# A transformer block on one core: inverse roots by a power on GpSimd, the way from attention to FFN one head longer, and router steps with one operand in PSUM

## The chip, the cores and the metric

The kernel runs on one core of one Trainium2 chip. The metric is the device time of one launch in microseconds, from the first instruction of the program to its last.

## What is computed

For eight batches of 512 tokens with 128 features (float32), one block: adaptive layer norm, attention with 16 heads of 64, a gated residual, a second adaptive layer norm, a mixture of experts (16 experts, 4 chosen per token in 2 of 4 groups, plus a shared one), a gated residual.

```python
h = _layernorm(x) * (1 + ca) + sa
x = x + ga * attn(h)
h = _layernorm(x) * (1 + cb) + sb
x = x + gb * ffn(h)

# attn: q and k divided by their norms, logits clamped by tanh
x = x * rsqrt(mean(x ** 2) + eps) * w
q = q / max(norm(q), 1e-12) * (gamma_q + 1) * 8
sim = tanh(q @ k.T / 50) * 50 * 64 ** -0.5
out = softmax(sim) @ v @ Wo

# ffn: router, then every expert weighted by combine (0 where it is not chosen)
scores = sigmoid(x @ router.T); sc = scores + e_bias
group_scores = sum of the two largest sc in each group of 4
masked = sc where the group is one of the 2 best, else 0
idx = top_k(masked, 4); w = scores[idx] / (sum + 1e-20) * 2.5
out = sum_e combine_e * down_e(silu(gate_e(x)) * up_e(x)) + shared(x)
```

## The kernel before

Tokens lie in tiles of 128 partitions, four to a batch (NT = 4). The program is a software pipeline that a hand has written out: each engine has one function `slot(b, h)` for head h of batch b, and `run` calls it for b = -1 to 8 with 16 heads each (a hardware loop for batches 2 to 5, the rest unrolled, the last two cut short). All engines walk the same slots, each in its own fixed order, and wait for each other on counting semaphores; nothing reorders them.

In slot (b, h) these stages run side by side:
- attention of head h + 1: the scores S on TensorE (PE), tanh and exp on ScalarE (ACT) into pr, the upper half-precision part ph = pr on GpSimd (POOL, L438), the rest pl = pr - ph on VectorE (DVE, L1019), then for head h the product with V (PE, L628 to L630), the reciprocal of the sums (L1030) and the scaled output O_sb (L1032);
- projections some heads ahead: q and k of step h + 12, their squares on POOL (sq, L427) and sums on DVE (ss, L990), the factor gamma (L431), the product of q, k with their inverse norms hn on POOL (L457) for step h + 7, and its split into two half-precision parts (L462, L466);
- for the batch before, the second norm and the FFN: nine tiles of 128 hidden features, one a head from head FFN0 = 6 on, each with tanh on ACT (L572) and four products on DVE (L1047, L1053), the weighting hj (L1015) and the down product on PE (L852).

Inverse square roots are made on DVE by `inverse_root` (L916 to L924): a shift, a subtraction and three of Newton's iterations with three instructions each, eleven in all, spread over the places p = 0 to 7 of a slot by tables (L1106, L1109, L1111). They are needed for the norms of q and k once a group of four heads (h = 0, 4, 8, 12, on nx of 128x32, with the tokens' 4 columns 128x36), for the first norm and the RMS norm (h = 0 and 4), and for the second norm (LN2, h = 3, 128x4). The result is copied to hn (L1115).

The way from attention to the FFN: in head 2 the attention's output projection ends and is scaled (L1168), in head 3 DVE adds the residual (L1174), takes the moments and the root and standardizes the tokens into xh (L939) at the end of the slot; in head 4 PE transposes xh (L599), ACT applies the modulation (aux, L539), PE makes the router's logits (L826) and ACT their exp (L558); in head 5 and 6 DVE runs the router's fourteen steps (`route`, L1211 to L1277), and the FFN's tiles begin in head 6.

The router's steps are instructions on tiles of 128x64 elements or less, and both operands lie in SBUF (ex, sco, scb, g1, gs, bt, eq, cmb).

## Time and profile before

| | |
|---|---|
| median of 3 runs | 1410.51 us (1410.26 to 1415.96) |
| span of the profiled execution | 1408.9 us |
| mean granted TensorE clock | 0.91 of full speed |
| the three runs | 1415.96, 1410.26, 1410.51 us |

The profiled execution is told by its span, from the first to the last instruction that the profiler recorded; it lies 1.6 us below the median of the runs. In the profile an engine's busy time is what its instructions took, waits inside an instruction for a port of the memory included; the time in which it stood before an instruction is told apart, with what ended it. PE is TensorE, PEld its weight loads, DVE VectorE, ACT ScalarE, POOL GpSimd. L1019 is line 1019 of the kernel before.

### The profile page before, as it was taken

What the parts mean: (1) busy time and instruction counts of PE and PEld (TensorE: products, weight loads), DVE (VectorE), ACT (ScalarE), POOL (GpSimd) and SP (SyncE); (2) the same over time, 40 slices, a digit from 0 to 9 for tenths busy, and PEclk for the clock granted to TensorE, in tenths of its full rate; (3) what the DMA queues carried; (4) which work ended last, traced back from release to release, by engine and by line L of the source; (5) the groups of instructions that cost most, each with busy time, mean ns of one, the idle gap of its engine ahead of it and who ended that gap; (6) DMA issues with size and microseconds to landing.
All of it is one profiled execution on the core that took longest, in us unless ns stands there. A gap on an engine that the chain in (4) does not pass through costs nothing. (4 is left out here: it accounts for less than half of the span.)

```text
span 1408.9 us, 29317 instructions
## 1 busy us (share of the span) xinstructions
PE 1053.4 (75%) x10662; PEld 745.3 (53%) x10662; DVE 1156.9 (82%) x2125; ACT 859.5 (61%) x1172; POOL 990.1 (70%) x773
## 2 busy tenths in 40 slices
PE   3567778578786887778786778868877688777867
PEld 2444455466555664556554565546645466455544
DVE  5877789998789878998879987998879888688656
ACT  1477886556765766667656667657655576566621
POOL 2687888758986778778777688867778667775210
PEclk9989999889998999999998999989988899889988
DMA  4010001000010001000010000100010000000000
GB/s 166 5 34 16 16 17 31 16 1 17 16 39 16 17 12 30 16 16 17 17 40 16 2 16 19 39 16 17 3 30 16 16 16 17 19 13 16 16 16 7
DMA packets 19675, 30.43 MB, mean 22 GB/s; under 512 B 2112, under 2 KB 14400, under 8 KB 19392
## 3 DMA queue, kind: packets, MB, share of 16 engines
q1 hardware_dynamic: 19520, 28.40, 7.3%
q8 instruction: 92, 1.51, 0.5%
q14 instruction: 63, 0.52, 0.1%
HBM read 9.52 MB, written 2.10 MB: 8 GB/s over the span
## 5 line engine op out<-in xcount | busy, mean ns | idle before, releaser
L438 POOL TENSOR_SCALAR ph<-pr 128x2048 f16<-128x2048 f32 x128 | 248.2, 1939 | 260.1 <-ACT pr L489 259.8
L1019 DVE TENSOR_TENSOR pl<-pr,ph 128x2048 f16<-128x2048 f32 x128 | 316.7, 2474 | 4.2 <-POOL ph L438 4.2
L489 ACT ACTIVATE pr<-pr 128x1024 f32<-128x1024 f32 x256 | 270.4, 1057 | 0.0
L480 ACT ACTIVATE pr<-S 128x1024 f32<-128x1024 f32 x256 | 261.3, 1024 | 4.5 <-DVE pl L1019 4.5
L628 PE MATMUL O<-Vh,ph 128*128 128x65 f16 x2048 | 224.0, 203 | 3.3 <-DVE O_sb L1032 3.3
L629 PE MATMUL O<-Vl,ph 128*128 128x64 f16 x2048 | 223.0, 201 | 0.0
L630 PE MATMUL O<-Vh,pl 128*128 128x65 f16 x2048 | 222.7, 202 | 0.0
L466 POOL TENSOR_TENSOR qks<-qk,qks 128x512 f16<-128x512 f32 x128 | 210.2, 1642 | 10.7
L613 PE MATMUL S<-QK 128*128 128x512 f16 x512 | 206.9, 404 | 1.7 <-DMA KS<-QK 1.7
L614 PE MATMUL S<-QK,KS 128*128 128x512 f16 x512 | 204.3, 399 | 0.0
L628 PEld LDWEIGHTS O<-Vh,ph 128*128 128x128 f16 x2048 | 199.9, 103 | 7.8 <-DVE pl L1019 4.3
L629 PEld LDWEIGHTS O<-Vl,ph 128*128 128x128 f16 x2048 | 201.3, 104 | 4.8 <-issue 1.4
L499 ACT ACTIVATE QK<-M 128x1024 f16<-128x1024 f16 x128 | 130.9, 1023 | 118.1 <-PE M L647 115.7
L630 PEld LDWEIGHTS O<-Vh,pl 128*128 128x128 f16 x2048 | 200.7, 103 | 0.0
L457 POOL TENSOR_TENSOR qk<-qk,hn 128x512 f32<-128x512 f32 x128 | 140.1, 1095 | 13.8 <-DVE hn L1115 13.3
L462 POOL TENSOR_SCALAR qks<-qk 128x512 f16<-128x512 f32 x128 | 130.3, 1018 | 25.3 <-POOL qk L457 19.4
L427 POOL TENSOR_TENSOR sq<-qk 128x512 f32<-128x512 f32 x101 | 135.9, 1345 | 9.8 <-DVE ss L990 9.8
L572 ACT ACTIVATE xh<-M 128x256 f32<-128x256 f32 x126 | 48.4, 384 | 150.8 <-PE M L592 145.5
L647 PE MATMUL M<-ident,qks 128*128 128x128 f16 x1024 | 83.8, 228 | 65.8 <-DVE Vl L1001 52.4
L990 DVE TENSOR_REDUCE ss<-sq 128x8 f32<-128x512 f32 x128 | 87.0, 680 | 55.0 <-POOL sq L427 52.4
L431 POOL TENSOR_TENSOR qk<-qk,gam 128x256 f32<-128x256 f32 x128 | 110.3, 862 | 22.5 <-ACT sq L513 7.4
L647 PEld LDWEIGHTS M<-ident,qks 128*128 128x128 f16 x1024 | 67.5, 103 | 85.9 <-issue 56.4
(202 smaller groups left out, 2475.4 us busy)
## 6 DMA issues: line engine op xcount, KB each, us to landing
KS<-QK SPq DMA_DIRECT2D x64, 256.0 KB, 3.6
x_in<-in_x SPq DMA_DIRECT2D x8, 256.0 KB, 2.9
x<-in_x SPq DMA_DIRECT2D x8, 256.0 KB, 3.5
out<-hb SPq DMA_DIRECT2D x8, 256.0 KB, 2.6
pr<-in_wqkv SPq DMA_DIRECT2D x1, 1536.0 KB, 7.0
OT<-in_wg SPq DMA_DIRECT2D x1, 576.0 KB, 10.9
OT<-in_wu SPq DMA_DIRECT2D x1, 576.0 KB, 11.8
wd_sb<-in_wd SPq DMA_DIRECT2D x1, 576.0 KB, 12.8
```

Source lines behind the costliest of these rows:

```text
L438: nc.gpsimd.tensor_scalar(ph[:, h % 2].rearrange("p a q -> p (a q)"), pr[:, h % 2].rearrange("p a q -> p (a q)"), 1.0, 0.0, ALU.mult, ALU. ...
L457: nc.gpsimd.tensor_tensor(v, v, hn[:, t * 2 * GH:(t + 1) * 2 * GH].unsqueeze(2) .to_broadcast((P, 2 * GH, DH)), ALU.mult).then_inc(qn_d, 1)
L466: nc.gpsimd.tensor_tensor(qks[:, (h + 7) % 2, :, 1, :], qk[:, par, t].rearrange("p r (h d) -> p (r h) d", d=DH), qks[:, (h + 7) % 2, :, 0, ...
L480: nc.scalar.activation(pr[:, k, 2 * u:2 * u + 2, :], S[u][:], ACT.Tanh, scale=QSCALE * QSCALE / SOFTCLAMP).then_inc(tanh_d, 1)
L489: nc.scalar.activation(half, half, ACT.Exp, scale=SOFTCLAMP * DH ** -0.5).then_inc(exp_d, 1)
L613: mm(S[u][:, a, :], QK[:, 1, r, ks], QK[:, 0, r, :], start=True, stop=False)
L614: last = mm(S[u][:, a, :], KS[:, r, ks], QK[:, 0, r, :], start=False, stop=True)
L628: mm(o, ph[:, k % 2, t, qs], Vh[:, t, k, :], start=(t == 0), stop=False)
L629: mm(o[:, 0:DH], ph[:, k % 2, t, qs], Vl[:, t, k, :], start=False, stop=False)
L630: last = mm(o, pl[:, k % 2, t, qs], Vh[:, t, k, :], start=False, stop=(t == NT - 1))
L647: last = nc.tensor.transpose(T16[:, n, :], qks[:, (h + 5) % 2, n].rearrange("p a d -> p (a d)"), ident16[:])
L1019: V.tensor_tensor(pl[:, h % 2], pr[:, h % 2], ph[:, h % 2], ALU.subtract).then_inc(plo_rdy, 1)
```

## The change

Three things change.
- **The power.** `inverse_root`, its tables and the copy to hn are gone. DVE writes nx as before and signals it; at the end of its slot in heads 0, 4, 8 and 12 POOL computes hn = nx ** half, element by element, with half filled with -0.5 (128x36, 128x32 or 128x4), and in head 3 the same for LN2. DVE's standardizing reads hn, and waits for the power in head 1 (first norm) and at the end of head 3 (second norm).
- **The chain.** FFN0 goes from 6 to 7. PE's transposes of xh go from the middle of head 4 to behind its values; ACT's modulation and the logits go to head 5, the router's steps to heads 6 and 7, the tiles to heads 7 to 15, the last down product and the FFN output's scaling to head 0 of the next batch, its transposes to head 1 (now through the bank ACC), and the attention's output projection to heads 1 and 2.
- **The router.** One operand of nearly each step lies in PSUM, in the bank ACC, which is free then; two intermediate results are written twice, once to each memory. Four shifted additions of the running sum become one scan instruction.

```diff
-FFN0 = 6
-VEC_STEPS = 147
+FFN0 = 7
+VEC_STEPS = 86
...
+        n2x, n2t = ACC[:, 0:NT], ACC[:, NT:2 * NT]
+        sco_p, scb_p, gs_p, eq_p = quiet(0, NT, E), quiet(64, NT, E), quiet(128, NT, NG), quiet(144, NT * NG, NG)
+        tie_p, run_p, add_p, cmb_p, sum_p = (quiet(208, NT, E), quiet(272, NT, E), quiet(336, NT, E),
+                                             quiet(400, NT, E), ACC[:, 464:464 + NT])
...
+                    powers(b, h)
+
+                def powers(b, h):
+
+                    norms = h % GH == 0 and live(b, h, 8)
+                    tokens = h in (0, 4) and batch(b + 1)
+                    if norms or tokens:
+                        cols = slice(0 if norms else NW, NW + NT if tokens else NW)
+                        hold(pool, nx_rdy, GROUPS * b + GROUPS + h // GH + 1)
+                        nc.gpsimd.tensor_tensor(hn[:, cols], nx[:, cols], half[:, cols], ALU.pow).then_inc(hn_rdy, 1)
+                    if h == 3 and batch(b - 1):
+                        pool.wait_ge(n2_rdy, b)
+                        nc.gpsimd.tensor_tensor(hn[:, NW + NT:], nx[:, NW + NT:], half[:, NW + NT:],
+                                                ALU.pow).then_inc(n2_pow, 1)
...
+                    if h == 5 and batch(c):
+
+                        act.wait_ge(x2_ps, b)
+                        nc.scalar.activation(h2T[:], M7[:], ACT.Identity, scale=modC[:, 4:5],
+                                             bias=modC[:, 3:4]).then_inc(h2_rdy, 1)
...
-                    if h == 4 and batch(c):
-
-                        act.wait_ge(x2_ps, b)
-                        nc.scalar.activation(h2T[:], M7[:], ACT.Identity, scale=modC[:, 4:5],
-                                             bias=modC[:, 3:4]).then_inc(h2_rdy, 1)
...
+                    if h == 0 and batch(b - 2) and not (isinstance(b, int) and b > NB):
+                        down(b - 1, NJ - 1)
+                    if h == 1 and batch(b - 2):
+
+                        pe.wait_ge(yT_rdy, b - 1)
+                        transpose4(ACC, lambda t: aT[:, t * P:(t + 1) * P]).then_inc(y_ps, 1)
...
-                        output_projection(b, 6, PAIRS)
+                        output_projection(b, 4, PAIRS)
...
-                    if h == 4 and batch(c):
-
-                        pe.wait_ge(x1_rdy, NT * b)
-                        if live(b, h, -4):
-                            pe.wait_ge(ot_rdy, PAIRS * b + 1)
-                        transpose4(M7, lambda t: xh[:, t, :]).then_inc(x2_ps, 1)
+                    if h == 5 and batch(c):
+
+                        if first(c):
+                            pe.wait_ge(ld_wr, 16)
+                        pe.wait_ge(h2_rdy, b)
+                        for t in range(NT):
+                            last = mm(ACC[:, t * E:(t + 1) * E], h2T[:, t * P:(t + 1) * P], wr_sb[:],
+                                      start=True, stop=True)
...
-                    if h == 0 and batch(b - 2):
-
-                        pe.wait_ge(yT_rdy, b - 1)
-                        if live(b, h, -3):
-                            pe.wait_ge(ot_rdy, PAIRS * b - 1)
-                        transpose4(M7, lambda t: aT[:, t * P:(t + 1) * P]).then_inc(y_ps, 1)
                     if not batch(c):
                         return
-                    if h == 0:
+                    if h == 1:
                         if first(c):
                             pe.wait_ge(ld_wo, 16)
-                        output_projection(b, 0, 3)
-                    if h == 1:
-                        output_projection(b, 3, 6)
+                        if batch(b - 2):
+                            pe.wait_ge(out_rdy, b - 1)
+                        output_projection(b, 0, 4)
                     if h == 2:
 
                         pe.wait_ge(aT_rdy, b)
                         transpose4(ACC, lambda t: aT[:, t * P:(t + 1) * P]).then_inc(at_ps, 1)
                     if h == 4:
 
-                        if first(c):
-                            pe.wait_ge(ld_wr, 16)
-                        pe.wait_ge(h2_rdy, b)
-                        for t in range(NT):
-                            last = mm(ACC[:, t * E:(t + 1) * E], h2T[:, t * P:(t + 1) * P], wr_sb[:],
-                                      start=True, stop=True)
-                        last.then_inc(lg_ps, 1)
+                        pe.wait_ge(x1_rdy, NT * b)
+                        if live(b, h, -4):
+                            pe.wait_ge(ot_rdy, PAIRS * b + 1)
+                        transpose4(M7, lambda t: xh[:, t, :]).then_inc(x2_ps, 1)
...
-                def inverse_root(cols, steps):
...
-                    if norms or tokens:
-
-
-                        cols = slice(0 if norms else NW, NW + NT if tokens else NW)
-                        if p == 1 and h == 0:
-                            settled()
-                        if p == 1 and norms:
+                    if (norms or tokens) and p == 1:
+
+                        if norms:
                             par = ((h + 8) // GH) % 2
                             dve.wait_ge(ss_rdy, HEADS * b + h + 8 + GH)
-                            done(settled().tensor_tensor(nx[:, 0:NW].rearrange("p (t n) -> p t n", n=2 * GH),
-                                                         ss[:, par], clamp[:].unsqueeze(2).to_broadcast((P, NT, 2 * GH)), ALU.max))
-                        if h in (0, 4):
-                            inverse_root(cols, ((), (0, 1, 2), (3, 4, 5), (6,), (7,), (8,), (9,), (10,))[p])
+                            hold(dve, hn_rdy, GROUPS * b + GROUPS + h // GH)
+                            settled().tensor_tensor(nx[:, 0:NW].rearrange("p (t n) -> p t n", n=2 * GH),
+                                                    ss[:, par], clamp[:].unsqueeze(2).to_broadcast((P, NT, 2 * GH)),
+                                                    ALU.max).then_inc(nx_rdy, 1)
                         else:
-
-                            inverse_root(cols, ((), (0, 1, 2), (3, 4, 5), (6,), (7,), (), (), ())[p])
-                    if h in (9, 13) and p == 1 and live(b, h, 7):
-                        inverse_root(slice(0, NW), (8, 9, 10))
-                    if norms and h in (0, 4) and p == 7 or h in (9, 13) and live(b, h, 7) and p == 2:
-                        if live(b, h - h % GH, 7):
-                            dve.wait_ge(qn_d, HEADS * b + h - h % GH + 8)
-                        settled().tensor_copy(hn[:], ny[:, 0:NW]).then_inc(hn_rdy, 1)
+                            settled()
+                            dve.sem_inc(nx_rdy, 1)
...
-                        if h == 0 and p == 2:
+                        if h == 0 and p == 5:
                             dve.wait_ge(dn_ps, NJ * (b - 1))
                             V.tensor_scalar(aT[:], ACC[:], modC[:, 5:6], None, ALU.mult).then_inc(yT_rdy, 1)
-                        if h == 1 and p == 1:
+                        if h == 1 and p == 2:
                             dve.wait_ge(y_ps, b - 1)
                             dve.wait_ge(stored, 16 * (b - 1))
-                            V.tensor_tensor(o_sb.rearrange("p t d -> p (t d)"), M7[:],
+                            V.tensor_tensor(o_sb.rearrange("p t d -> p (t d)"), ACC[:],
                                             x1[:].rearrange("p t d -> p (t d)"), ALU.add).then_inc(out_rdy, 1)
...
-                        places = ((), (0, 1), (2, 3), (), (4,), (5, 6, 7), (8, 9), ())
-                        inverse_root(LN2, places[p])
                         if p == 7:
-                            inverse_root(LN2, (10,))
-                            settled()
+                            dve.wait_ge(n2_pow, b)
                             for t in range(NT):
                                 standardize(x1, LN2, t, x1_rdy)
-                    if h == 5:
+                    if h == FFN0 - 1:
...
-                        done(V.tensor_tensor(g1[:, :, 0:3], v[:, :, 0:3], v[:, :, 1:4], ALU.add))
-                        done(V.tensor_tensor(g1[:, :, 3:5], v[:, :, 0:2], v[:, :, 2:4], ALU.add))
-                        done(V.tensor_tensor(g1[:, :, 5], v[:, :, 0], v[:, :, 3], ALU.add))
+                        done(V.tensor_tensor(g1[:, :, 0:3], v[:, :, 0:3], w[:, :, 1:4], ALU.add))
+                        done(V.tensor_tensor(g1[:, :, 3:5], v[:, :, 0:2], w[:, :, 2:4], ALU.add))
+                        done(V.tensor_tensor(g1[:, :, 5], v[:, :, 0], w[:, :, 3], ALU.add))
...
                         done(V.tensor_reduce(need[:], sel[:], AX_X, ALU.add))
-                        done(V.tensor_tensor(runs[0][:, :, now], tie[:, :, now], tie[:, :, E - 1:2 * E - 1], ALU.add))
-                        done(settled().tensor_tensor(runs[1][:, :, now], runs[0][:, :, now],
-                                                     runs[0][:, :, E - 2:2 * E - 2], ALU.add))
-                    if step == 7:
-                        done(settled().tensor_tensor(runs[0][:, :, now], runs[1][:, :, now],
-                                                     runs[1][:, :, E - 4:2 * E - 4], ALU.add))
+                        done(V.tensor_tensor_scan(run_p.rearrange("p t e -> p (t e)"),
+                                                  seg[:].rearrange("p t e -> p (t e)"),
+                                                  tie_p.rearrange("p t e -> p (t e)"), 0.0, ALU.mult, ALU.add))
```

The places at which the order moves, first DVE in batch 6 from behind the sums of head 3 to the pl of head 4, in the kernel before (xh is the standardized tile, nt_ and ny belong to Newton's steps):

```order
L1019 TENSOR_TENSOR pl<-pr,ph 128x2048 [waits phi_d]
L920 SCALAR_TENSOR_TENSOR nt_<-ny 128x4 [waits vec]
L922 TENSOR_TENSOR nt_<-nt_,nx 128x4 [waits vec]
L924 SCALAR_TENSOR_TENSOR ny<-nt_,ny 128x4 [waits vec]
L1030 RECIPROCAL rd<-O 128x4 [waits ot_ps,o_rdy,o_ps]
L920 SCALAR_TENSOR_TENSOR nt_<-ny 128x4 [waits vec]
L922 TENSOR_TENSOR nt_<-nt_,nx 128x4 [waits vec]
L1032 TENSOR_TENSOR O_sb<-O,rd 128x4x64 [waits vec]
L924 SCALAR_TENSOR_TENSOR ny<-nt_,ny 128x4 [waits vec]
L939 TENSOR_SCALAR xh<-x,mv,ny 128x128 [waits vec]
```

and in the changed kernel, up to the next pl:

```order
L1027 TENSOR_TENSOR pl<-pr,ph 128x2048 [waits phi_d]
L1038 RECIPROCAL rd<-O 128x4 [waits ot_ps,o_rdy,o_ps]
L1040 TENSOR_TENSOR O_sb<-O,rd 128x4x64 [waits vec]
L947 TENSOR_SCALAR xh<-x,mv,hn 128x128 [waits n2_pow]
L947 TENSOR_SCALAR xh<-x,mv,hn 128x128 x3
L998 TENSOR_REDUCE ss<-sq 128x8 [waits sq_d,ms_rdy]
L1108 TENSOR_TENSOR nx<-ss,clamp 128x32 [waits vec,hn_rdy,ss_rdy]
L1009 SCALAR_TENSOR_TENSOR Vl<-M,rV,Vh 128x256 [waits v_ev]
L1027 TENSOR_TENSOR pl<-pr,ph 128x2048 [waits phi_d]
```

The six steps of LN2 behind pl are gone, and a wait for the power stands ahead of the first standardized tile; the eleven steps on 128x36 that followed L1103 in head 4 are gone too.

POOL in the loop's batch, from the end of head 3 to the end of head 4, in the changed kernel; before, the same rows stand there without L492 and L489:

```order
L477 TENSOR_TENSOR qks<-qk,qks 128x8x64 [waits qhi_d]
L492 TENSOR_TENSOR hn<-nx,half 128x4 [waits n2_rdy]
L438 TENSOR_TENSOR sq<-qk 128x512 [waits qk_ev,ss_rdy]
L441 REGISTER_ALU
L442 TENSOR_TENSOR qk<-qk,gam 128x256 [waits sq_d]
L372 ISA
L449 TENSOR_SCALAR ph<-pr 128x2048 [waits exp_d,o_ps]
L468 TENSOR_TENSOR qk<-qk,hn 128x512 [waits kg_d,hn_rdy]
L473 TENSOR_SCALAR qks<-qk 128x8x64 [waits qn_d,t_ps]
L477 TENSOR_TENSOR qks<-qk,qks 128x8x64 [waits qhi_d]
L489 TENSOR_TENSOR hn<-nx,half 128x36 [waits nx_rdy]
```

The two powers stand between the last part of q and k of one head and the squares of the next, ahead of ph.

PE in batch 6, head 4, before:

```order
L590 MATMUL M<-wqkv_sb,hV 128x256 [waits qk_ev]
L591 MATMUL M<-wqkv_sb,hV 128x256
L592 MATMUL M<-wqkv_sb,hV 128x256
L599 MATMUL M<-ident,xh 128x128 [waits ot_rdy,x1_rdy]
L599 MATMUL M<-ident,xh 128x128 x3
L628 MATMUL O<-Vh,ph 128x65 [waits o_rdy,v_evac,plo_rdy]
```

and in the changed kernel, where the values' last matmul is the first row:

```order
L655 MATMUL O<-Vh,pl 128x65
L624 MATMUL M<-ident,xh 128x128 [waits ot_rdy,x1_rdy]
L624 MATMUL M<-ident,xh 128x128 x3
L672 MATMUL M<-ident,qks 128x128 [waits v_evac,qlo_rdy]
L672 MATMUL M<-ident,qks 128x128 x7
L638 MATMUL S<-QK 128x512 [waits tanh_d]
```

The transposes of xh now stand behind the values and ahead of the next head's transposes of q and k.

## Rows read from the trace of the kernel before

**Rows 1.** The page, busy time, share of the span and instructions of each engine

```profile
PE 1053.4 (75%) x10662; PEld 745.3 (53%) x10662; DVE 1156.9 (82%) x2125; ACT 859.5 (61%) x1172; POOL 990.1 (70%) x773
```

**Rows 2.** Timeline, DVE, batch 3 from before head 0: start, us, engine, line, operation

```profile
537.74 2.83 DVE L1019 TENSOR_TENSOR pl<-pr,ph 128x2048 f16<-128x2048 f32 x1
...
551.01 2.28 DVE L1019 TENSOR_TENSOR pl<-pr,ph 128x2048 f16<-128x2048 f32 x1
...
579.15 2.28 DVE L1019 TENSOR_TENSOR pl<-pr,ph 128x2048 f16<-128x2048 f32 x1
...
593.51 2.28 DVE L1019 TENSOR_TENSOR pl<-pr,ph 128x2048 f16<-128x2048 f32 x1
...
624.94 2.40 DVE L1019 TENSOR_TENSOR pl<-pr,ph 128x2048 f16<-128x2048 f32 x1
...
637.46 2.39 DVE L1019 TENSOR_TENSOR pl<-pr,ph 128x2048 f16<-128x2048 f32 x1
...
662.57 2.71 DVE L1019 TENSOR_TENSOR pl<-pr,ph 128x2048 f16<-128x2048 f32 x1
...
676.26 2.28 DVE L1019 TENSOR_TENSOR pl<-pr,ph 128x2048 f16<-128x2048 f32 x1
...
701.41 2.83 DVE L1019 TENSOR_TENSOR pl<-pr,ph 128x2048 f16<-128x2048 f32 x1
```

**Rows 3.** Timeline, POOL, the six instructions of head 11 in batch 3

```profile
658.41 1.03 POOL L427 TENSOR_TENSOR sq<-qk 128x512 f32<-128x512 f32 x1
659.53 0.73 POOL L431 TENSOR_TENSOR qk<-qk,gam 128x256 f32<-128x256 f32 x1
660.22 1.90 POOL L438 TENSOR_SCALAR ph<-pr 128x2048 f16<-128x2048 f32 x1
662.09 1.04 POOL L457 TENSOR_TENSOR qk<-qk,hn 128x512 f32<-128x512 f32 x1
663.42 2.34 POOL L462 TENSOR_SCALAR qks<-qk 128x512 f16<-128x512 f32 x1 [0.29 <-POOL qk L457]
665.84 1.16 POOL L466 TENSOR_TENSOR qks<-qk,qks 128x512 f16<-128x512 f32 x1
```

**Rows 4.** Timeline, DVE, head 12 of batch 3

```profile
668.98 1.76 DVE L916 TENSOR_SCALAR nt_<-nx 128x32 int32<-128x32 int32 x1
```

**Rows 5.** Groups by form, whole span: count, busy us, mean ns, idle before

```profile
L1053 DVE SCALAR_TENSOR_TENSOR hb<-xh,M 128x256 f32<-128x256 f32 x112 | 47.1, 421 | 5.5
...
L1030 DVE RECIPROCAL rd<-O 128x4 f32<-128x4 f32 x128 | 22.0, 172 | 1.2 <-PE O L630 1.2
...
L916 DVE TENSOR_SCALAR nt_<-nx 128x32 int32<-128x32 int32 x18 | 14.9, 826 | 0.6
...
L1272 DVE RECIPROCAL need<-need 128x4 f32<-128x4 f32 x8 | 1.4, 172 | 0.0
```

**Rows 6.** Waits from 581 to 596 us: us in total, times, longest

```profile
PE M L599 <- DVE xh L939: 5.3, 1, 5.3
```

**Rows 7.** Groups of DVE in batch 3 (540.58 to 704.24 us), router lines

```profile
L1246 DVE TENSOR_TENSOR eq<-scb,top 128x64 f32<-128x64 f32 x1 | 1.9, 1932 | 0.0
...
L1236 DVE SCALAR_TENSOR_TENSOR scb<-gm,scb 128x64 f32<-128x64 f32 x1 | 0.6, 642 | 0.0
...
L1273 DVE TENSOR_TENSOR cmb<-cmb,need 128x64 f32<-128x64 f32 x1 | 0.2, 226 | 0.0
```

**Rows 8.** Timeline, the tail: PE's output projection, LN2's first step, the standardizing

```profile
1355.73 4.46 PE L762 MATMUL ACC<-OT,wo_sb 128*128 128x512 f32 x10
...
1363.97 0.17 DVE L916 TENSOR_SCALAR nt_<-nx 128x4 int32<-128x4 int32 x1
...
1366.15 1.11 DVE L939 TENSOR_SCALAR xh<-x,mv,ny 128x128 f32<-128x128 f32 x4
```

**Rows 9.** Groups of DVE by line, whole span: Newton's five lines, first and last

```profile
L920 DVE SCALAR_TENSOR_TENSOR nt_<-ny 128x32 f32<-128x32 f32 (+2 forms) x126 | 73.6, 584 | 3.0
...
L918 DVE TENSOR_SCALAR ny<-nt_ 128x32 int32<-128x32 int32 (+2 forms) x42 | 26.1, 620 | 1.5
```

More of the change, by code:

```diff
@@ L112, in block_kernel @@
         aux = sb("aux", [P, SEQ])
-        hn = sb("hn", [P, NW])
+        hn = sb("hn", [P, NW + 2 * NT])
+        half = sb("half", [P, NW + 2 * NT])
         rV = sb("rV", [P, NT])
@@ L517, in slot @@
                         nc.scalar.activation(hQ[0][:], upQ, ACT.Copy).then_inc(hQ_hi, 1)
-                    if h == 5 and batch(c):
+                    if h == FFN0 - 1 and batch(c):
                         act.wait_ge(h2_up, b)
@@ L1203, in route @@
                 def route(step):
[L1206 to L1209 removed]
                     if step == 0:
[L1211 removed]
+                        done(settled().tensor_scalar(sco_p, sco_p, 1.0, None, ALU.add))
+                        done(settled().reciprocal(sco_p, sco_p))
```

136 lines of the change are left out of this document (64 added, 72 removed).

## The prediction

> **What bounds the kernel now.** I read the page's first lines first, then the time from one head to the next, then what the engines do inside a cheap head and inside a dear one, and last the waits. No engine is full: DVE is busy for 82% of the span, POOL for 70%, ACT for 61% and PE's matmuls for 75% [rows 1]. So the bound changes along the span, and a share says little. The pulse of the program is one instruction, the difference pl = pr - ph on DVE, once per head. The timeline of its starts gives the length of each head, from the end of one pl to the end of the next [rows 2]. In batch 3 that is 12.7 us for head 0, 28.1 for heads 1 to 3 together, 14.4 for head 4, 31.5 for heads 5 to 7, 12.5 for head 8, 25.4 for heads 9 to 11, 13.3 for head 12 and 25.7 for heads 13 to 15: 163.7 us in all. Heads 9 to 11 and 13 to 15 take 8.5 us each on average; four heads, those in which the norms' inverse roots begin, take 12.5 to 14.4.
>
> A cheap head is set by POOL. In head 11 its six instructions follow each other, 1.03 + 0.73 + 1.90 + 1.04 + 2.34 + 1.16 = 8.2 us [rows 3]. The 2.34 us one starts at 663.42, beside pl, and ends at 665.76, just after pl ends (665.28): the two hold each other up. So POOL's 70% hides a full engine in these heads.
>
> A dear head is set by DVE. In head 12 the first of Newton's eleven steps, on 128x32 elements, takes 1.76 us [rows 4]; the mean over the 18 of its shape is 0.83 [rows 5], and in the drained tail, on 128x4, it takes 0.17 [rows 8]. Such steps wait for POOL to let go of SBUF. And everything waits for DVE: in the stretch around head 4 TensorE stands 5.3 us for the normalized tokens (xh) [rows 6]. Between these heads the engines are loosely coupled, so a head ends when DVE has worked off its list.
>
> **What the change does to each head.** I call P the time of one power on POOL. For each batch from 1 to 6 (relative to batch 3):
> - Head 0: eleven Newton steps leave DVE, the FFN's last product moves in. I set it to a cheap head, 8.5 us: -4.2.
> - Heads 1 to 3: three leftover steps and five of LN2's leave, the FFN output's scaling and its add stay. The rest (moments, the split of the tokens) is unchanged: 28.1 to 27.1: -1.0.
> - Head 4: no Newton steps, and PE's transposes of xh now come behind the values of the head before, so the 5.3 us stand goes. Late next is the standardizing of four tiles, which waits for the power. Cheap head 8.5, plus 1.3 of POOL for the split of hQ, plus 0.9 for the tiles: 10.7, -3.7.
> - Heads 5 to 7: head 5 becomes cheap (8.5); the router's first half goes to head 6 (9.2, with the split of h2), its second half beside the first FFN tile to head 7 (9.4). 31.5 to 27.1: -4.4.
> - Head 8: 8.5 and 0.3 for the maximum that stays: 8.8, -3.7.
> - Heads 9 to 11: the three late steps in head 9 leave, 25.4 to 24.9: -0.5.
> - Head 12: like head 8, 13.3 to 8.8: -4.5. Heads 13 to 15: -0.6 for the late steps and +0.6 for the FFN tile that head 15 gets: 0.
>
> Sum: -22.0 us a batch. Against it stand five powers, which I count in full, because they sit at the end of POOL's slot and POOL is what bounds a cheap head; their inputs are written early in the same slot, so they wait for nothing there, and what is queued behind each is the next head's squares, the product with gamma and then ph. The standardizing in head 1 and head 4 waits on DVE for a power, with the sum of squares and pl behind it; as POOL needs 3.7 us (1.03 + 0.73 + 1.90) [rows 3] from there to the end of ph, about as long as DVE's list until pl, only P itself counts.
>
> The router's 30 small instructions lie inside the terms of heads 6 and 7. Eight of them, from 1.93 us down to 0.64 and together 8.5, are blocked ones; one of the same size that meets nothing takes 0.23 [rows 7]. With one operand in PSUM they should all be of the short kind: the products that read one tile in SBUF and one in PSUM hold 421 ns on average over 112 of them for four times the elements, with no trace of blocking [rows 5]. Does PSUM cost more in itself? A reciprocal of 4 elements takes 172 ns from PSUM and 172 ns from SBUF [rows 5], so I add nothing. The Trainium skill (VectorE: DVE Perf Modes, the section on the TRN2 errata) states 120 fixed cycles with a PSUM source against 58 with SBUF; by that some 25 router steps would cost 65 ns more each, an estimate of 13 us over eight batches, so 1316 us instead of 1303. The trace disagrees with it for the reciprocal.
>
> The whole: six batches x -22.0 = -132.0. Batch 0 has three such heads with less beside them, about -3.2 each: -9.5. Batch 7 has only heads 0 and 4 with norms, and the router: -12. The prologue has four Newton chains in the open, the tail one; such a chain is 2.18 us (1363.97 to 1366.15) [rows 8]: -10.9. The tail gets the attention's output projection later (ten of its matmuls take 4.5 us there [rows 8]; half of it comes to stand on the path): +2. Together -162.4 us, and 42 powers (five in each of six batches, three in batch 7, four in batch 0, four in the prologue, one in the tail): **1408.9 - 162.4 + 42 P**. Break-even is P = 3.9 us.
>
> **What is P?** No row shows a power. Below: a POOL instruction with two tensors takes 0.73 us for 256 elements and 1.03 for 512 [rows 3], so 0.43 us and 1.2 ns an element; 36 elements as a plain product would be 0.47 us. Above nothing excludes much: a power is a logarithm and an exponential in steps, and at 0.04 us for a pass over 36 elements 20 passes give 1.3 us, 60 give 3 us. DVE takes eleven passes for the same root; a general power should need about twice that, so I take 1.3. That gives 1408.9 - 162.4 + 54.6 = 1301. The span shown is 1.6 us below the median of the runs (1410.5), so I forecast **1303 us**. With 0.47 it is 1268, with 3.0 it is 1374.
>
> **The rivals.**
> - **A slow power, the other side.** If a power takes more than 3.9 us the kernel loses. It is one mechanism: the instruction at the end of POOL's slot delays the next ph, and with it pl, TensorE and ACT. At 6 us it is 1410.5 - 162.4 + 252 = 1500 us. For it: no POOL row has a hard function, and the spread of elements over partitions gives it 32 or 36 positions to walk. Against it: the positions are few. 0.14. The Trainium skill (GPSIMD Engine Reference, Performance versus the Vector engine) calls this engine the wrong one for elementwise work and gives about 12 cycles an element for code with branches on data; by that 36 elements would add an estimated 0.36 us a power and the time 15 us, 1318, still a gain. No run here shows it.
> - **The cover is thinner than I think.** When DVE is relieved, the chain from PE's transposes through ACT's copy and exponential to ph may hold the dear heads at about half their excess: half of 162.4, 81, minus 55 for the powers: 1384 us. For it: head 4's PE stall is 5.3 us, and the projections and logits keep their places on PE. Against it: cheap heads run at 8.5 with the same PE and ACT work. 0.12.
> - **Router steps are no shorter.** If PSUM does not free them (they still write SBUF tiles beside POOL), the excess of the eight stays: 8.5 us for the eight against 1.8, of which about half was on the path, 3 us a batch, 7 batches: 1324 us. 0.08.
> - **Moderate power**, 2.2 to 3.8 us, all else as forecast: about 1370 us. 0.06.
> - **Nothing** within 0.5%: 0.04.
>
> **How the numbers follow.** The forecast proper (P from 0.47 to 2.2) has 0.56 and spans 1255 (a little more hidden than counted) to 1340. Adding the next three rivals takes the range to 1385; above lie 0.14 and 0.04, below some 0.02. Faster by over 0.5% is 0.56 + 0.12 + 0.08 + 0.06 = 0.82, within it 0.04, slower 0.14. Half a per cent, 7 us, is about what a measurement of this kernel can tell from none.
>
> **What would show it.** The starts of pl in batch 3 should lie 8.5 to 9.5 us apart (plus P in heads 1, 4, 5, 9, 13), none over 12.5. The power's line gives P outright. DVE's busy time should fall by the 226 us of Newton's five lines [rows 9] and some 50 for the router (8.5 - 1.8 in each of seven batches), to about 880. POOL should become the busiest engine, and its idle time before ph should shrink. PE's stand before xh should be under 1 us. I am wrong on the size if P is over 2.2, wrong in sign if it is over 3.9, and wrong in the cause if dear heads stay over 11 us while P is short.

## The result and the profile after

The changed kernel takes 1459.3 us (median of four runs) against 1413.2 us for the kernel before, measured beside it: a ratio of 1.030, 95% interval 1.026 to 1.035. It is slower, and the forecast of 1303 us is missed by 156 us. The profiled execution has a span of 1459.7 us.

First the page of the kernel after, with the busy times that answer to [rows 1]:

```profile
PE 1079.5 (74%) x10662; PEld 760.2 (52%) x10662; DVE 941.6 (65%) x1623; ACT 859.2 (59%) x1172; POOL 1245.0 (85%) x817
```

DVE lost 215 us of work (1156.9 to 941.6), and POOL won 255 (990.1 to 1245.0). POOL is now the busiest engine by far. Most of what it won is in the groups by form of the kernel after (all of the four groups of the power; count, busy us, mean ns, idle before):

```profile
L489 POOL TENSOR_TENSOR hn<-nx,half 128x32 f32<-128x32 f32 x18 | 110.0, 6112 | 0.1
...
L489 POOL TENSOR_TENSOR hn<-nx,half 128x36 f32<-128x36 f32 x14 | 102.2, 7301 | 0.0
...
L492 POOL TENSOR_TENSOR hn<-nx,half 128x4 f32<-128x4 f32 x8 | 8.1, 1010 | 19.1 <-DVE nx L940 19.1
...
L489 POOL TENSOR_TENSOR hn<-nx,half 128x4 f32<-128x4 f32 x2 | 2.6, 1324 | 11.4 <-DVEq L1113 11.4
```

The 42 powers take 110.0 + 102.2 + 8.1 + 2.6 = 222.9 us, 5.3 us each on average, where the forecast had 1.3. The timeline of batch 3 of the kernel after shows the five of one batch, each at the end of POOL's slot:

```profile
576.80 8.18 POOL L489 TENSOR_TENSOR hn<-nx,half 128x36 f32<-128x36 f32 x1
...
618.22 1.01 POOL L492 TENSOR_TENSOR hn<-nx,half 128x4 f32<-128x4 f32 x1
...
626.02 8.18 POOL L489 TENSOR_TENSOR hn<-nx,half 128x36 f32<-128x36 f32 x1
...
668.40 7.48 POOL L489 TENSOR_TENSOR hn<-nx,half 128x32 f32<-128x32 f32 x1
...
710.92 5.43 POOL L489 TENSOR_TENSOR hn<-nx,half 128x32 f32<-128x32 f32 x1
```

The 5.43 us one and the 1.01 us one met nothing: 28 columns more cost 4.42 us, 0.158 us a column, on a fixed part of about 0.4 us. The 7.48 us one is the same instruction with 2.05 us of standing beside pl; the two of 36 columns hold such a wait too. In all 14 powers of this kernel that stand, DVE had begun pl while POOL's instruction before the power (L477) still ran, and pl ends 2.18 to 2.20 us after the power's start. So pl stands first until L477 is through, and then the power stands for nearly the whole of pl.

The starts of pl in the timeline of DVE, kernel after, batch 3, for the same heads as in [rows 2] (the end of the head before, then of heads 0, 3, 4, 7, 8, 11, 12 and 15):

```profile
564.28 2.28 DVE L1027 TENSOR_TENSOR pl<-pr,ph 128x2048 f16<-128x2048 f32 x1
...
575.80 3.18 DVE L1027 TENSOR_TENSOR pl<-pr,ph 128x2048 f16<-128x2048 f32 x1
...
612.71 2.49 DVE L1027 TENSOR_TENSOR pl<-pr,ph 128x2048 f16<-128x2048 f32 x1
...
625.67 2.54 DVE L1027 TENSOR_TENSOR pl<-pr,ph 128x2048 f16<-128x2048 f32 x1
...
657.58 2.30 DVE L1027 TENSOR_TENSOR pl<-pr,ph 128x2048 f16<-128x2048 f32 x1
...
667.60 3.00 DVE L1027 TENSOR_TENSOR pl<-pr,ph 128x2048 f16<-128x2048 f32 x1
...
697.54 2.71 DVE L1027 TENSOR_TENSOR pl<-pr,ph 128x2048 f16<-128x2048 f32 x1
...
707.65 2.29 DVE L1027 TENSOR_TENSOR pl<-pr,ph 128x2048 f16<-128x2048 f32 x1
...
739.58 2.28 DVE L1027 TENSOR_TENSOR pl<-pr,ph 128x2048 f16<-128x2048 f32 x1
```

The length of each stretch in us (from the end of one pl to the end of another), worked out from these rows and from the same rows of the first experiment below, in which each power is a product. The column "forecast" is that of the prediction's terms without P:

| heads of batch 3 | before | forecast, P left out | after | with products |
|---|---|---|---|---|
| 0 | 12.7 | 8.5 | 12.4 | 12.5 |
| 1 to 3 | 28.1 | 27.1 | 36.2 | 27.4 |
| 4 | 14.4 | 10.7 | 13.0 | 12.2 |
| 5 to 7 | 31.5 | 27.1 | 31.7 | 25.8 |
| 8 | 12.5 | 8.8 | 10.7 | 10.7 |
| 9 to 11 | 25.4 | 24.9 | 29.7 | 24.8 |
| 12 | 13.3 | 8.8 | 9.7 | 9.7 |
| 13 to 15 | 25.7 | 25.7 | 31.9 | 26.3 |
| sum | 163.7 | 141.7 | 175.3 | 149.3 |

The dear heads of before did get cheaper, heads 8 and 12 above all. But the head behind each large power (1, 5, 9 and 13) takes 12.1 to 15.1 us, where the product leaves it at 7.0 to 9.2. A power lies behind the head's other work on POOL, so it shows up in the next head. There the next squares, gamma product and ph stand behind it.

In head 1 there is one more wait. The timeline of DVE, kernel after, from the end of head 0:

```profile
585.12 0.88 DVE L1140 COPY modA<-modT 128x6 f32 x1 [4.92 <-POOL hn L489]
585.92 0.33 DVE L947 TENSOR_SCALAR xh<-x_in,mv,hn 128x128 f32<-128x128 f32 x1
586.18 0.67 DVE L998 TENSOR_REDUCE ss<-sq 128x8 f32<-128x512 f32 x1
586.77 3.02 DVE L947 TENSOR_SCALAR xh<-x_in,mv,hn 128x128 f32<-128x128 f32 x2
589.72 0.68 DVE L1130 TENSOR_TENSOR hb<-ACC,x 128x512 f32<-128x512 f32 x1
```

and the waits of the kernel after from 581 to 605 us:

```profile
ACT QK L524 <- PE M L672: 11.7, 1, 11.7
...
PE ACC L792 <- DVE hb L1130: 6.2, 1, 6.2
...
DVE modA L1140 <- POOL hn L489: 4.9, 1, 4.9
```

DVE stands 4.9 us for the joint power. The output's add (shown as hb) is queued behind it, TensorE's output projection waits 6.2 us for that add, and the next transposes of q and k are queued behind the projection, so ScalarE stands 11.7 us. Head 2 is 14.2 us long for it. How much of the loss this chain is had to be tested, since a long instruction and a badly placed one look alike here.

### The profile page after: what moved, and what is told of

It is laid out like the page before. It is cut to its first block and busy times, and to the rows that moved or that the text cites. A ratio compares the mean times of both kernels' runs of the same rounds, so it can differ in the third digit from the quotient of the medians.

```text
span 1459.7 us, 28664 instructions
## 1 busy us (share of the span) xinstructions
PE 1079.5 (74%) x10662; PEld 760.2 (52%) x10662; DVE 941.6 (65%) x1623; ACT 859.2 (59%) x1172; POOL 1245.0 (85%) x817
## 5 line engine op out<-in xcount | busy, mean ns | idle before, releaser
L1027 DVE TENSOR_TENSOR pl<-pr,ph 128x2048 f16<-128x2048 f32 x128 | 350.0, 2735 | 41.3 <-POOL ph L449 41.2
L489 POOL TENSOR_TENSOR hn<-nx,half 128x32 f32<-128x32 f32 (+2 forms) x34 | 214.9, 6320 | 11.5 <-DVEq L1113 11.4
L524 ACT ACTIVATE QK<-M 128x1024 f16<-128x1024 f16 x128 | 131.1, 1024 | 155.1 <-PE M L672 153.3
L638 PE MATMUL S<-QK 128*128 128x512 f16 x512 | 212.7, 415 | 0.0
L477 POOL TENSOR_TENSOR qks<-qk,qks 128x512 f16<-128x512 f32 x128 | 198.1, 1548 | 10.7
L473 POOL TENSOR_SCALAR qks<-qk 128x512 f16<-128x512 f32 x128 | 178.7, 1396 | 24.7 <-POOL qk L468 18.2
L998 DVE TENSOR_REDUCE ss<-sq 128x8 f32<-128x512 f32 x128 | 87.2, 682 | 170.3 <-POOL sq L438 157.6
L468 POOL TENSOR_TENSOR qk<-qk,hn 128x512 f32<-128x512 f32 x128 | 164.8, 1287 | 0.0
L672 PE MATMUL M<-ident,qks 128*128 128x128 f16 x1024 | 92.7, 243 | 46.7 <-DVE Vl L1009 30.3
L438 POOL TENSOR_TENSOR sq<-qk 128x512 f32<-128x512 f32 x101 | 121.3, 1201 | 0.0
L442 POOL TENSOR_TENSOR qk<-qk,gam 128x256 f32<-128x256 f32 x128 | 103.7, 810 | 16.1 <-ACT sq L543 8.1
L580 ACT ACTIVATE OT<-M 128x512 f32<-128x512 f32 x64 | 38.2, 598 | 132.6 <-PE M L624 132.6
## 6 DMA issues: line engine op xcount, KB each, us to landing
OT<-in_wu SPq DMA_DIRECT2D x1, 576.0 KB, 12.8
```

The source lines that it names most:

```text
L473: nc.gpsimd.tensor_scalar(qks[:, (h + 7) % 2, :, 0, :], qk[:, par, t].rearrange("p r (h d) -> p (r h) d", d=DH), 1.0, 0.0, ALU.mult, ALU.a ...
L477: nc.gpsimd.tensor_tensor(qks[:, (h + 7) % 2, :, 1, :], qk[:, par, t].rearrange("p r (h d) -> p (r h) d", d=DH), qks[:, (h + 7) % 2, :, 0, ...
L489: nc.gpsimd.tensor_tensor(hn[:, cols], nx[:, cols], half[:, cols], ALU.pow).then_inc(hn_rdy, 1)
L638: mm(S[u][:, a, :], QK[:, 1, r, ks], QK[:, 0, r, :], start=True, stop=False)
L1027: V.tensor_tensor(pl[:, h % 2], pr[:, h % 2], ph[:, h % 2], ALU.subtract).then_inc(plo_rdy, 1)
```

## The experiments

Theory 1: the time of the powers on POOL is the loss, nearly one for one, and all other parts do what was forecast. Theory 2: the loss is mostly the wait in head 1 and its queue. Theory 3: the relief of DVE is taken over by other waits, so that the change would bring little even with short powers.

### A product in place of each power (e1_product)

```diff
-                pool.memset(half[:], -0.5).then_inc(built, 1)
+                pool.memset(half[:], 0.01).then_inc(built, 1)
...
-  nc.gpsimd.tensor_tensor(hn[:, cols], nx[:, cols], half[:, cols], ALU.pow)
+  nc.gpsimd.tensor_tensor(hn[:, cols], nx[:, cols], half[:, cols], ALU.mult)
```

> The change with each of its powers on GpSimd replaced by a product of the same operands in the same place (with 0.01 in place of -0.5, so what the tokens and the queries are scaled with is not their inverse root). Nothing else moves, not one wait. Theory 1 (the time of the powers on GpSimd is the loss, the rest of the change brings what was forecast): a product of this size is taken for 0.45 us, so 42 x (5.3 - 0.45) = 204 us go, and the time is 1455 - 204 = 1251, 1240 to 1290. Theory 2 (the powers cost little beyond the wait of VectorE in head 1, 4.9 us a batch, and what queues behind it): at most 60 us go, 1395 or more. Theory 3 (the relief of VectorE is replaced by other waits, so that even with short powers the change brings little): 1330 to 1400.

Measured: 1274.0 us, ratio 0.901 (0.898 to 0.904), span 1270.4. The groups by form of this kernel for the products, all four:

```profile
L489 POOL TENSOR_TENSOR hn<-nx,half 128x36 f32<-128x36 f32 x14 | 22.1, 1579 | 0.0
L489 POOL TENSOR_TENSOR hn<-nx,half 128x32 f32<-128x32 f32 x18 | 16.9, 936 | 0.1
...
L492 POOL TENSOR_TENSOR hn<-nx,half 128x4 f32<-128x4 f32 x8 | 3.7, 458 | 19.1 <-DVE nx L940 19.1
...
L489 POOL TENSOR_TENSOR hn<-nx,half 128x4 f32<-128x4 f32 x2 | 1.0, 502 | 11.4 <-DVEq L1113 11.4
```

They hold 43.7 us, 179.2 less than the powers, and the span is 189.3 shorter: 1.06 us for each us taken off POOL (1.03 by the medians). Theory 2 (1395 or more) and theory 3 (1330 or more) fall. The table above says the same of theory 2: of the 26.0 us that the products take off batch 3, heads 1 to 3 have 8.8, and the rest lies in heads where no such queue stands. The powers hold VectorE up no more than the products do: it is busy for 941.6 us with powers and 945.6 with products. TensorE's mean granted clock is 0.954 with products and 0.896 with powers (0.910 before); how much of the 189 us this makes, no run separates. The time lies above the 1251 of theory 1 because a product holds 1.04 us on average and not 0.45. The timeline of POOL in this kernel shows the two kinds, one that starts while DVE is at pl and one that does not:

```profile
539.96 2.31 POOL L489 TENSOR_TENSOR hn<-nx,half 128x36 f32<-128x36 f32 x1
...
614.13 0.25 POOL L489 TENSOR_TENSOR hn<-nx,half 128x32 f32<-128x32 f32 x1
```

The same 2.05 us of standing as with the powers, on 0.25 us of work.

### Three products in a row (e10_three_products)

```diff
+                        for k in range(2):
+                            nc.gpsimd.tensor_tensor(spare[:, k, cols], nx[:, cols], half[:, cols],
+                                                    ALU.mult).then_inc(sp_d, 1)
                         nc.gpsimd.tensor_tensor(hn[:, cols], nx[:, cols], half[:, cols], ALU.mult)
```

> The change with each power replaced by three products of the same size one behind the other (two go to spare tiles), about 3 x 43.7 = 131 us on GpSimd in place of 223 (the powers) and 44 (one product). Between these two the time rose by 185 us for 179 us of work. If GpSimd's time counts in full from the first microsecond on: 1274 + 87 x 1.03 = 1364, 1355 to 1375. If a first part of it is hidden and the rest costs more than its own time: 1330 or less. If the power costs by something other than its duration (a port that it holds): 1330 or less as well.

Measured: 1289.0 us, ratio 0.912 (0.909 to 0.915), span 1285.4. I had expected 1364 and took the size of the probe wrong: I multiplied the mean of a product with its standing in it, and only the first of a row stands. The timeline of POOL in this kernel:

```profile
545.81 2.53 POOL L495 TENSOR_TENSOR spare<-nx,half 128x36 f32<-128x36 f32 x2
548.30 0.26 POOL L497 TENSOR_TENSOR hn<-nx,half 128x36 f32<-128x36 f32 x1
```

All products of this kernel together hold 56.5 us by its groups, 12.8 more than one each, and the span is 15.0 us longer. So the run tells the same as the first, at the cheap end: about 1.2 us of span for each us of POOL, with runs that differ by 3 us, nothing hidden. It does not reach the middle between 56 and 223 us. Nor does it decide against the last two cases of the expectation, which also gave 1330 or less: the time came out low because the probe was small.

### The three parts alone and in pairs (e2 to e5, e11, e12)

Three parts make up the change: the power P, the spread of the chain S, the shorter router steps R. Each kernel is the one before with some of them, for instance for the power alone:

```diff
+                        nc.gpsimd.tensor_tensor(hn[:, cols], nx[:, cols], half[:, cols], ALU.pow).then_inc(hn_rdy, 1)
-                            inverse_root(cols, ((), (0, 1, 2), (3, 4, 5), (6,), (7,), (8,), (9,), (10,))[p])
```

for the spread alone:

```diff
-FFN0 = 6
+FFN0 = 7
-                output_projection(b, 0, 3)
+                output_projection(b, 0, 4)
```

and for the router steps alone:

```diff
-    done(settled().tensor_tensor(cmb[:], sel[:], sco[:], ALU.mult))
+    done(settled().tensor_tensor(cmb_p, sel[:], sco_p, ALU.mult))
```

Spread and router steps, without the power:

> The change without its powers: the chain spread over a head more and the shorter router steps, with Newton's steps on VectorE as before. By the forecast's terms the heads without Newton's steps gain 1.0 + 4.4 + 0.5 = 5.9 us in each of six batches, with a share in batch 0 and batch 7: about 40 us. Theory 1: 1412 - 40 = 1372, 1350 to 1395. Theory 3: within 10 us of the kernel before.

The power alone:

> The kernel before with the powers alone: chain and router steps as before. By the forecast's terms the heads with Newton's steps gain 4.2 + 3.7 + 3.7 + 4.5 = 16.1 us in each of six batches, 97 us, with 11 us ahead of the batches and behind them and about 15 us in batches 0 and 7: 122 us; the powers cost 223 us. Theory 1: 1412 - 122 + 223 = 1513, 1490 to 1530. Theory 3 (VectorE's relief is worth little): above 1550. Theory 2 (the powers are mostly covered): 1440 or less.

The spread alone:

> The kernel before with the chain spread alone (FFN from head 7, router in heads 5 to 7, the output projection in heads 1 and 2, the output's transposes one head later). The forecast gave the cut of heads 5 to 7 mainly to this spread and the router steps together; if the spread has most of it, this is 1412 - 25 = 1387, 1375 to 1400; if the router steps have it, within 8 us of the kernel before.

The router steps alone:

> The kernel before with the shorter router steps alone. The spread alone was measured at 1434.7 us and both together at 1393.9, so the router steps bring 41 us beside the spread. If the two parts add up, the router steps alone give 1415 - 41 = 1374, 1365 to 1382, and the spread is a loss in itself. If the router steps only gain where the spread gives them three heads (and the spread only where the steps are short), they give 1400 to 1415.

Power and router steps:

> The change without the spread: powers on GpSimd and shorter router steps. The router steps brought 38 to 41 us with Newton's steps, the spread cost 20. If all parts add up: 1480 - 39 = 1441, and so 18 below the change. If GpSimd alone sets the pace with the powers, neither the router steps nor the spread matter and it gives 1470 to 1485.

Power and spread:

> The change without the shorter router steps: powers and spread. With this run all eight combinations of the three parts are measured. If the parts add up as in the seven others (power +59 to +67, spread +20 to +27, router steps -38 to -48), this gives 1480 + 24 = 1504 from the power alone, or 1459 + 45 = 1504 from the change, 1495 to 1515. If the router's long steps are hidden behind GpSimd's powers: 1475 to 1490.

Measured, medians in us:

| | none | with the power |
|---|---|---|
| neither | 1413 | 1480.3, ratio 1.047 (1.043 to 1.050) |
| spread | 1434.7, ratio 1.014 (1.011 to 1.018) | 1503.4, ratio 1.063 (1.060 to 1.067) |
| router steps | 1373.5, ratio 0.974 (0.972 to 0.976) | 1432.2, ratio 1.014 (1.010 to 1.017) |
| both | 1393.9, ratio 0.987 (0.982 to 0.991) | 1459.3, ratio 1.030 (1.026 to 1.035) |

The parts add up to within 10 us. The power costs 59 to 69 us wherever it stands, the router steps bring 39 to 48, and the spread costs 20 to 27, in all four places. The expectation for the spread alone (1387) was missed, and both without the power (1372) came out at the upper end of its range, since I had given the spread a gain. The power alone was forecast at 1513, 1490 to 1530, and lies below that range, since the relief of DVE was sized too low. Once the first runs were known, 1374, 1441 and 1504 were forecast from sums and 1373.5, 1432.2 and 1503.4 measured.

Where does the spread lose? Beside the router steps and without the power, in head 9 above all, 11.1 us against 9.1 in the median of batches 2 to 7. There no part of the moved chain stands, only an FFN tile, which with the spread is tile 2 and not tile 3. First the windows from the end of pl of head 8 to that of head 9, batch 4, without the spread and then with it (us; busy of PE, PEld, DVE, ACT, POOL; clock, DMA share, GB/s). Router steps alone:

```profile
783.80:793.00 9.20, 8.81 (x101) 6.89 (x100) 6.86 (x16) 6.91 (x10) 5.53 (x4) 1.00 0.01 3
```

Router steps and spread:

```profile
795.90:807.00 11.10, 10.71 (x105) 7.76 (x104) 6.82 (x16) 6.93 (x10) 5.55 (x4) 0.92 0.01 3
```

The waits of these two windows, in the same order:

```profile
ACT xh L582 <- PE M L602: 6.1, 1, 6.1
```

```profile
ACT xh L582 <- PE M L602: 8.8, 1, 8.8
```

DVE, ACT and POOL do the same work in both; TensorE is busy for 1.9 us more, and ScalarE's tanh of the gate waits 2.7 us longer for it. TensorE's timeline in the kernel with the spread has a down product just ahead of the gate's:

```profile
795.47 2.06 PE L847 MATMUL ACC<-hj,wd_sb 128*128 128x512 f32 x2
796.53 1.20 PE L600 MATMUL M<-h,wg_sb 128*128 128x256 f32 x1
```

The gate so begins after pl of head 8 has ended (795.95), and both run slowly. From 792.4 to 796.5 the granted clock is 0.50, the lower of the two levels (1.2 GHz), from 796.5 to 798.0 it is 0.62, then 1.00; TensorE had been busy for 0.25 of the 5.5 us before 792.4, and for 7.4 of the 13.9 us before the window. Without the spread TensorE was busy for 9.7 of the 14.0 us before, the clock is 0.50 from 781 to 783 us and back at 1.00 by 784.4, and the same gate product begins at 783.13, before that pl ends at 783.92. So an FFN tile got a worse place among TensorE's instructions there, as far as the rows of this one head show; no run moves that tile alone. The other losing places (about 1 us each in heads 15, 2 and 6) I did not follow up. Nor does head 9 explain the loss in the change: with the power it takes 12.1 us with the spread and 13.2 without, and there heads 2 (13.9 against 11.6), 7 (10.0 against 8.6), 0 (10.0 against 8.7), 8 and 15 are the longer ones. Why the spread costs those 27 us stays open.

### The tokens' power ahead of the norms' (e6_split)

```diff
-  nc.gpsimd.tensor_tensor(hn[:, cols], nx[:, cols], half[:, cols], ALU.pow).then_inc(hn_rdy, 1)
+  if tokens:
+      nc.gpsimd.tensor_tensor(hn[:, NW:NW + NT], nx[:, NW:NW + NT], half[:, NW:NW + NT],
+                              ALU.pow).then_inc(tk_rdy, 1)
+  if norms:
+      nc.gpsimd.tensor_tensor(hn[:, 0:NW], nx[:, 0:NW], half[:, 0:NW], ALU.pow).then_inc(hn_rdy, 1)
```

> The change with the power of the tokens' 4 columns taken out of the joint 36-column power and put ahead of it (1.0 us, then the power of 32 columns, 5.4), so that VectorE's wait in head 1 for the tokens' root ends some 6 us earlier. GpSimd's own time stays about the same. Theory 1 (GpSimd's sum of work is what counts): 1459 + 14 x (1.0 + 5.4 - 6.1) = 1463, within 8 us of the change. Theory 2 (the wait in head 1 and its queue, output projection, transposes, query copy, cost what head 2 is long by): 4 to 6 us in head 2 of seven batches go, 1425.

Measured: 1452.9 us, ratio 1.032 (1.028 to 1.037); the interval overlaps that of the change. The timeline of POOL in this kernel, batch 3, and then its row of DVE's wait over the whole span:

```profile
570.07 3.06 POOL L489 TENSOR_TENSOR hn<-nx,half 128x4 f32<-128x4 f32 x1
573.10 5.43 POOL L492 TENSOR_TENSOR hn<-nx,half 128x32 f32<-128x32 f32 x1
```

```profile
DVE modA L1146 <- POOL hn L489: 9.3, 5, 2.7
```

The wait fell from 45.6 us (8 times) in the kernel after to 9.3. The median is 6 us lower, which is not clear of noise: the ratio is no lower than that of the change, and the runs of the two kernels spread over 13.7 us (change) and 15.3 us (this one). But the wait has moved rather than gone. DVE now stands for the next squares, which are queued behind POOL's 32 columns. The waits from 574 to 600 us in this kernel:

```profile
DVE ss L1004 <- POOL sq L438: 6.8, 2, 5.8
```

Over the whole span this wait holds 202.7 us, against 157.6 in the kernel after, and the output's add is queued behind it as before: ScalarE's wait for the transposes of q and k is 154.0 us against 153.3. So the run did not take theory 2's queue away. The queue hangs on POOL's work ahead of the squares, whichever wait shows it, and POOL's busy time did not fall (1248.6 us against 1245.0).

### Eight Newton steps in place of eleven (e7_eight_steps)

```diff
-MAGIC = 1597463007.0
+MAGIC = 1595932665.0
...
-  done(v.scalar_tensor_tensor(Y, T, 1.5, Y, ALU.add, ALU.mult))
+  done(v.scalar_tensor_tensor(Y, T, 1.68191391 if k == 4 else 1.5, Y, ALU.add, ALU.mult))
```

> Chain and router parts without the power, and on VectorE Newton's eleven steps cut to eight (first iteration with constants 0.703952 and 1.681914 and another magic number, so that two iterations come to 8e-7 relative). By the forecast's terms eleven steps in five places cost 16.1 us a batch, 0.29 us a step, so 15 steps less bring 4.4 us in each of six batches and 2 us ahead of them: 1394 - 28 = 1366, 1355 to 1380. If VectorE's steps are hidden there: 1394.

Measured: 1376.8 us, ratio 0.975 (0.972 to 0.978), so 17 us less than with eleven steps (1393.9), where 28 were expected. Three steps less in each of 42 roots are 126 steps, 0.14 us each, where the expectation had 0.29. The steps cut are no cheaper than the others: by the groups of the two kernels Newton's five lines hold 227.9 us with eleven steps and 165.3 with eight, 0.50 us for each step cut, and the mean of all is 0.49. So most of what these late steps hold was covered, or was taken over by other instructions: DVE's busy time as a whole fell by 41.1 us (1095.0 to 1053.9). Which of the two weighs more isn't shown.

### The root on ScalarE (e8_root_on_scalar, e9_scalar_root_no_spread)

VectorE takes the reciprocal in the same slot in which it filled nx, and ScalarE the square root at the end of its slot:

```diff
-  nc.gpsimd.tensor_tensor(hn[:, cols], nx[:, cols], half[:, cols], ALU.pow).then_inc(hn_rdy, 1)
+  settled().reciprocal(half[:, cols], nx[:, cols]).then_inc(nx_rdy, 1)
+  nc.scalar.activation(hn[:, cols], half[:, cols], ACT.Sqrt).then_inc(hn_rdy, 1)
```

> The change with each power replaced by a reciprocal on VectorE and a square root on ScalarE (which needs its table loaded before and the old one after it: 2 x 1.28 us by the load's row, with the root itself about 3 us, 42 times, 126 us on an engine that was busy 59% of the time). GpSimd has neither power nor product. Theory 1 (GpSimd's work sets the pace of the change): all but ScalarE's own delay goes; with half of that delay exposed 1274 - 44 + 63 = 1293, 1250 to 1340. If ScalarE's delay lies wholly on the path (it feeds GpSimd's copies): 1274 - 44 + 126 = 1356. If the loss lies elsewhere than in GpSimd: above 1400.

> The square root on ScalarE and the shorter router steps, without the spread of the chain (frame of the kernel before). The spread beside the router steps cost 1393.9 - 1373.5 = 20 us with Newton's steps. If the spread is a loss in itself: 1293 - 20 = 1273. If it only cost there because VectorE had Newton's steps in the same heads: 1290 to 1300.

Measured: 1293.2 us, ratio 0.917 (0.915 to 0.919), with the spread, and 1273.1 us, ratio 0.901 (0.898 to 0.904), without it, as expected in both. Both beat both kernels, and the second is 10% faster than the one before; the spread costs its 20 us here as well. The timeline of ScalarE in the first of them around one root:

```profile
546.61 1.28 ACT L585 ACT_TABLE_LOAD   x1
547.90 0.23 ACT L585 ACTIVATE hn<-half 128x36 f32<-128x36 f32 x1
548.04 1.01 ACT L510 ACTIVATE QK<-M 128x1024 f16<-128x1024 f16 x1
549.06 1.28 ACT L500 ACT_TABLE_LOAD   x1
```

The root itself takes 0.23 us; two table loads of 1.28 us stand around it, one ahead of the root and one ahead of the next exponential or tanh (78 loads for the 42 roots). In the second kernel ScalarE is busy for 964.9 us against 859.2 in the changed one. Some of these 106 us lie in gaps that ScalarE had anyway. With the products left out as well the time should be 1274 - 44 = 1230, so an estimate of 63 us of ScalarE's work and of VectorE's reciprocals (13.4 us) shows in the 1293.2. Moving the same root from POOL to the engine with the most idle time, with a reciprocal on DVE, takes 166 us off the change (1459.3 to 1293.2), though ScalarE needs up to 2.8 us a root too.

## Why the prediction was wrong

**The time of a power is the step that failed.** The prediction put it so: "DVE takes eleven passes for the same root; a general power should need about twice that, so I take 1.3." It took 5.3 us on average. The number of DVE's passes says nothing of POOL's power, whose time grows by 0.158 us for each column, while a product of 32 columns takes 0.25 us in all. The "positions are few" that spoke against a slow power are what it pays for: 36 columns of 0.158 us are 5.7 us. The upper figure was no bound either: "60 give 3 us" was made with the same pass, although the prediction said that nothing excludes much above. Put into the prediction's own sum the measured powers give 1408.9 - 162.4 + 222.9 = 1469.4 us against a span of 1459.7. So what came true is the rival of the slow power, which had 0.14 (the chances as written add up to 1.02, if the 0.02 below the range is not part of the 0.56), and all other terms together are off by 10 us. That they come so near is partly luck, since errors in both directions stand behind it (below). The rule weighed beside it (the Trainium skill, GPSIMD Engine Reference, Performance versus the Vector engine) led to an estimate of 0.36 us more a power. The row at 710.92 us shows 5.4 us, so that figure does not carry over to the power.

**That each us of a power counts in full** was right. The product shows 1.06 us of span for each us of POOL over the large step, the three products 1.17 over a small one. On the straight line between the kernel with products and the change, it breaks even at P = 1.04 + (1408.9 - 1270.4) / (1.06 x 42) = 4.2 us, where the prediction had 3.9.

**The relief of DVE** was sized a little low as a whole: with products the prediction's sum gives 1408.9 - 162.4 + 43.7 = 1290.2, and the span was 1270.4. Within a batch it was spread wrongly. Heads 0, 8 and 4 stayed at 12.5, 10.7 and 12.2 us with products; heads 5 to 7 gained more than said, 25.8 against 27.1. Head 4 meets the prediction's own sign of a wrong cause, a dear head over 11 us while P is short: DVE's Newton steps are gone from it and it still takes 12.2 us, with TensorE's stand before xh in it (below). The power alone has a span of 1480.6 with 212.7 us of powers in it, so its relief is 141 us if each us of them counts in full; the share in the forecast was 122.

**The router steps** did what was said. The three rows that answer to [rows 7], groups of DVE in batch 3 of the kernel after:

```profile
L1264 DVE TENSOR_TENSOR ACC<-ACC,wsum 128x64 f32<-128x64 f32 x1 | 0.2, 233 | 0.0
...
L1234 DVE SCALAR_TENSOR_TENSOR ACC<-gm,ACC 128x64 f32<-128x64 f32 x1 | 0.2, 229 | 0.0
...
L1244 DVE TENSOR_TENSOR ACC<-ACC,top 128x64 f32<-128x64 f32 x1 | 0.2, 222 | 0.0
```

The steps of 1.93 and 0.64 us are at 0.22 and 0.23. The router's lines hold 7.2 us in this batch against 14.6 before. The rival of unshortened steps is out. So is the estimate of 65 ns more with a source in PSUM, from the fixed cycles in the Trainium skill (VectorE: DVE Perf Modes, the section on the TRN2 errata): the product with the weights' sum took 226 ns from SBUF [rows 7] and takes 233 from PSUM, with its result in PSUM too, and the sum into sel, whose result stays in SBUF, took 218 ns (L1266) and takes 214 (L1257).

**The spread** was taken as part of a gain ("head 5 becomes cheap", "Heads 13 to 15: ... 0"). Head 5 did become cheap, 7.1 us in the median with spread and router steps, but the router steps alone bring it to 7.9, and heads 9, 15, 2 and 6 lose more. In sum the spread costs 20 to 27 us. This error was hidden in the total by the relief that was sized too low, and that is luck.

**TensorE's stand before xh** was forecast below 1 us and is 4.9 in batch 3. The cause isn't the time of the power. With products it is still 4.0, and the timeline of POOL and DVE in that kernel shows why:

```profile
532.98 0.20 POOL L492 TENSOR_TENSOR hn<-nx,half 128x4 f32<-128x4 f32 x1
...
533.22 4.71 DVE L947 TENSOR_SCALAR xh<-x,mv,hn 128x128 f32<-128x128 f32 x4 [2.71 <-POOL hn L492]
```

The root takes 0.20 us, but it stands at the end of POOL's slot; DVE waits 2.7 us for its turn there, then spends 4.7 on the four tiles beside POOL. The prediction looked at what DVE has to do and not at the place of the power in the other engine's order.

**DVE's busy time** came to 941.6 us, not 880. Newton's lines and the router's fell as said, and the copies to hn, 12.8 us that the prediction's sum left out, went too. But pl takes 2735 ns on average in the kernel after, 2474 before, which is 33 us over its 128, and the 64 tiles of xh take 61.7 us, 33.4 before. The power's time is not the reason, since with products pl takes 2711 ns and the tiles 60.8 us. In the timelines POOL starts an instruction inside 110 of the 128 pl, against 83 before, and such a pl takes 2.80 us on average, the others 2.35.

## What to carry to other kernels

An operation that no row shows has no upper bound from guesses at its passes. Before moving work to it, time one such instruction, at the size in question, since here that one number decides the sign. Work that leaves one engine should go to the one with idle time around it, not to the one that already sets the pace of the cheap stretches: the same roots cost 166 us less on ScalarE, table loads and DVE's reciprocals included. And when a change has parts, measure them one by one. One of the three here was a loss that the total did not show.

## What the hardware showed

- A power on POOL takes 1.01 us for 128x4 and 5.43 us for 128x32 elements, 0.158 us a column; a product of 128x32 takes 0.25 us.
- A small POOL instruction that starts beside DVE's pl, at the end of a POOL instruction for which pl itself stood, stands 2.05 us whatever it does: 2.31 in place of about 0.26 us for a product, 7.48 in place of 5.43 for a power, 3.06 in place of 1.01 for the small one. Of several in a row only the first stands (2.53 us for two, then 0.26 for the third). pl ends 2.18 to 2.20 us after its start.
- The square root on ScalarE takes 0.23 us for 128x36, and a change of table 1.28 us in each direction.
- A small DVE instruction on 128x64 takes 214 to 233 ns with an operand in PSUM, and 211 to 226 from SBUF when it meets nothing.
